# Both layer norms of an encoder layer: standardising moved from the vector engine to the scalar engine, with new instruction orders

## The diff under test

The subtraction of the mean and the multiplication by `rstd`, one DVE instruction per sequence and norm on a 128x256 tile in SBUF, become one ACT instruction with a scale and an offset per token. The offset is made of two small new instructions of 128x2 elements per norm and group: DVE negates the mean, POOL multiplies it by `rstd`. The steps of all five queues (SP, PE, ACT, DVE, POOL) are put in new orders, some of them an iteration earlier or later, and the dense products get other banks.

```diff
-BANK = {"xT": 1, "zT": 0, "v": 2, "q": 1, "cT": 0, "f1_0": 0, "k": 0, "f1_1": 1, "f1_2": 2, "f1_3": 1,
-        "wo": 0, "f2": 2}
+BANK = {"xT": 2, "zT": 0, "v": 1, "q": 1, "cT": 0, "f1_0": 1, "k": 0, "f1_1": 2, "f1_2": 0, "f1_3": 0,
+        "wo": 1, "f2": 2}
...
             def iteration(it):                       # PE
                 scores(it, 0)
+                ff_down(it - 3, 2)
                 z_transpose(it - 2)
+                probs_transpose(it - 1, 5)
+                scores(it, 1)
                 ff_down(it - 3, 3)
-                probs_transpose(it - 1, 5)
-                q_project(it + 1)
-                scores(it, 1)
...
+            def standardise(n, u, g, s_of, s_z):     # ACT
+
+                act.wait_ge(s_of, g + 1)
+                for b in range(GB):
+                    nc.scalar.activation(u[:, b, :], u[:, b, :], ACT.Identity, bias=offset[:, n, b:b + 1],
+                                         scale=rstd[:, n, b:b + 1]).then_inc(s_z, 1)
...
             def iteration(it):                       # ACT
...
                 take_probsT(it, 2)
+                norm2(it - 3)
+                exponentials(it, 6)
                 c_hi(it + 2)
-                exponentials(it, 6)
-                x_hi(it + 2)
                 take_probsT(it, 3)
+                q_hi(it + 2)
+                norm1(it - 1)
                 exponentials(it, 7)
                 z_hi(it - 1)
                 take_probsT(it, 4)
                 exponentials(it + 1, 0)
...
                 dve.wait_ge(s_mv, GB * (g + 1))      # DVE, moments
+                need(dve, s_of, g)
                 nc.vector.tensor_scalar(var_eps[:, n, :], mv[:, n, :, 1], LN_EPS, None, ALU.add).then_inc(s_ve, 1)
-
-            def standardise(n, u, g, s_rs, s_z):
-
-                dve.wait_ge(s_rs, g + 1)
-                for b in range(GB):
-                    nc.vector.tensor_scalar(u[:, b, :], u[:, b, :], mv[:, n, b, 0:1], rstd[:, n, b:b + 1],
-                                            ALU.subtract, ALU.mult).then_inc(s_z, 1)
+                nc.vector.tensor_scalar(neg_mean[:, n, :], mv[:, n, :, 0], -1.0, None, ALU.mult).then_inc(s_ve, 1)
...
             def rstd1(g):                            # POOL; rstd2 likewise
                 if exists(g):
-                    pool.wait_ge(s_ve1, g + 1)
+                    pool.wait_ge(s_ve1, 2 * (g + 1))
                     need(pool, s_z1, GB * g)
                     nc.gpsimd.tensor_tensor(rstd[:, 0, :], var_eps[:, 0, :], neg_half[:], ALU.pow).then_inc(s_rs1, 1)
+                    pool.wait_ge(s_rs1, g + 1)
+                    nc.gpsimd.tensor_tensor(offset[:, 0, :], neg_mean[:, 0, :], rstd[:, 0, :], ALU.mult).then_inc(s_of1, 1)
```

More of the change, by code:

```diff
@@ L31 @@
 ITERATIONS = range(-3, NG + 5)
-BANK = {"xT": 1, "zT": 0, "v": 2, "q": 1, "cT": 0, "f1_0": 0, "k": 0, "f1_1": 1, "f1_2": 2, "f1_3": 1,
-        "wo": 0, "f2": 2}
-HELD_BY = {"q": ("xT", 0), "f1_1": ("q", -3), "f1_3": ("f1_1", 0), "xT": ("f1_3", 4), "zT": ("cT", -3),
-        "f1_0": ("zT", 0), "k": ("f1_0", 3), "wo": ("k", -2), "cT": ("wo", 3), "v": ("f2", 3),
-        "f1_2": ("v", -2), "f2": ("f1_2", 0)}
+BANK = {"xT": 2, "zT": 0, "v": 1, "q": 1, "cT": 0, "f1_0": 1, "k": 0, "f1_1": 2, "f1_2": 0, "f1_3": 0,
+        "wo": 1, "f2": 2}
+HELD_BY = {"f1_1": ("f2", 1), "xT": ("f1_1", 4), "f2": ("xT", -4), "zT": ("cT", -3), "k": ("zT", 3),
+        "f1_2": ("k", -3), "f1_3": ("f1_2", 0), "cT": ("f1_3", 4), "f1_0": ("q", -3), "v": ("f1_0", 2),
+        "wo": ("v", -1), "q": ("wo", 3)}
 TAKES = {"q": KC, "k": KC}
@@ L125, in encoder_layer @@
         rstd = sb("rstd", [P, 2, GB])
+        neg_mean = sb("neg_mean", [P, 2, GB])
+        offset = sb("offset", [P, 2, GB])
         ps_scores = [psum(f"ps_scores{i}", [P, 4, S]) for i in range(2)]
@@ L174, in encoder_layer @@
         s_rs1 = sem("rstd1_ready")
+        s_of1 = sem("offset1_ready")
         s_z1 = sem("z1_ready")
@@ L181, in encoder_layer @@
         s_rs2 = sem("rstd2_ready")
+        s_of2 = sem("offset2_ready")
         s_z2 = sem("z2_ready")
@@ L275, in iteration @@
             def iteration(it):
+                store(it - 4)
+                spill_k(it + 1, 1)
+                stack_k(it + 1, 0)
+                stack_k(it + 1, 1)
+                next_x(it + 3)
                 next_c(it + 3)
[L277 to L280, removed]
+                load_residual(it)
+                stack_q(it + 2, 0)
+                spill_k(it + 2, 0)
                 stack_q(it + 2, 1)
[L282 to L285, removed]
             load_weight(0)
@@ L485, in iteration @@
                 scores(it, 2)
+                ff_up(it - 2, 1)
+                k_project(it + 1)
+                probs_transpose(it - 1, 7)
+                scores(it, 3)
                 v_project(it)
[L487 to L490, removed]
+                x_transpose(it + 2)
                 probs_transpose(it, 0)
+                ff_up(it - 2, 2)
                 scores(it, 4)
                 attend(it - 1)
-                ff_up(it - 2, 2)
                 probs_transpose(it, 1)
                 scores(it, 5)
+                probs_transpose(it, 2)
+                ff_up(it - 2, 3)
+                scores(it, 6)
                 out_project(it - 1)
-                ff_up(it - 2, 3)
-                probs_transpose(it, 2)
-                scores(it, 6)
                 ff_down(it - 2, 0)
@@ L503, in iteration @@
                 c_transpose(it + 2)
-                x_transpose(it + 2)
                 scores(it, 7)
+                q_project(it + 2)
                 ff_down(it - 2, 1)
                 probs_transpose(it, 4)
-                ff_down(it - 2, 2)
             for it in ITERATIONS:
@@ L594, in att_hi, with norm1, norm2 @@
                       .then_inc(s_hi["att"], 1)
+            def standardise(n, u, g, s_of, s_z):
[3 more added lines that the diff above has]
+                                         scale=rstd[:, n, b:b + 1]).then_inc(s_z, 1)
+            def norm1(g):
+                if exists(g):
+                    standardise(0, u1, g, s_of1, s_z1)
+            def norm2(g):
+                if exists(g):
+                    standardise(1, u2, g, s_of2, s_z2)
             def iteration(it):
[L597 to L600, removed]
+                h_hi(it - 2, 1)
+                k_hi(it + 1)
                 exponentials(it, 2)
                 take_probsT(it - 1, 7)
-                k_hi(it + 1)
+                x_hi(it + 2)
                 exponentials(it, 3)
+                h_hi(it - 2, 2)
+                take_probsT(it, 0)
                 att_hi(it - 1)
-                h_hi(it - 2, 1)
-                take_probsT(it, 0)
-                h_hi(it - 2, 2)
                 exponentials(it, 4)
@@ L621, in iteration @@
                 exponentials(it + 1, 0)
-                q_hi(it + 2)
+                take_probsT(it, 5)
+                exponentials(it + 1, 1)
+                h_hi(it - 1, 0)
+                take_probsT(it, 6)
             for it in ITERATIONS:
@@ L756, in statistics, with moments @@
                     nc.vector.bn_stats(stats[:, n, b, :], u[:, b, :]).then_inc(s_st, 1)
-            def moments(n, g, s_st, s_mv, s_ve):
+            def moments(n, g, s_st, s_mv, s_ve, s_of):
                 dve.wait_ge(s_st, GB * (g + 1))
@@ L791, in norm1_moments @@
                 if exists(g):
[L792 to L796, removed]
+                    moments(0, g, s_st1, s_mv1, s_ve1, s_of1)
             def norm2_sum(g):
@@ L812, in norm2_moments @@
                 if exists(g):
[L813 to L817, removed]
+                    moments(1, g, s_st2, s_mv2, s_ve2, s_of2)
             def iteration(it):
[L820 to L829, removed]
-                norm2_moments(it - 3)
[L831 to L835, removed]
+                reciprocals(it, 1)
+                h_full(it - 2, 1)
+                k_lo(it + 1)
+                maxima(it, 3)
+                norm2_moments(it - 3)
+                reciprocals(it, 2)
                 take_v(it)
-                maxima(it, 3)
-                reciprocals(it, 2)
-                norm2(it - 3)
                 maxima(it, 4)
-                k_lo(it + 1)
                 reciprocals(it, 3)
+                h_full(it - 2, 2)
                 att_lo(it - 1)
-                h_full(it - 2, 1)
                 maxima(it, 5)
-                h_full(it - 2, 2)
+                x_lo(it + 2)
+                reciprocals(it, 4)
+                maxima(it, 6)
+                h_full(it - 2, 3)
                 norm1_sum(it - 1)
-                reciprocals(it, 4)
                 norm1_stats(it - 1)
-                h_full(it - 2, 3)
-                maxima(it, 6)
                 reciprocals(it, 5)
@@ L854, in iteration @@
                 maxima(it, 7)
+                reciprocals(it, 6)
+                c_lo(it + 2)
+                maxima(it + 1, 0)
+                q_lo(it + 2)
+                z_lo(it - 1)
```

(26 more changed lines are left out.)

## What the kernel has to compute

```python
def layer_norm(x, g, b):
    mu = jnp.mean(x, axis=-1, keepdims=True)
    var = jnp.mean(jnp.square(x - mu), axis=-1, keepdims=True)
    return (x - mu) * jax.lax.rsqrt(var + LN_EPS) * g + b
...
q = (query @ Wq + bq).reshape(b, s, N_HEADS, D_K).transpose(0, 2, 1, 3)
k = (key @ Wk + bk).reshape(b, s, N_HEADS, D_K).transpose(0, 2, 1, 3)
v = (values @ Wv + bv).reshape(b, s, N_HEADS, D_K).transpose(0, 2, 1, 3)
scores = jnp.einsum('bhqd,bhkd->bhqk', q, k) / jnp.sqrt(jnp.float32(D_K))
scores = jnp.where(j < i, scores, NEG_INF)        # query i sees keys j < i
attn = jax.nn.softmax(scores, axis=-1)
attn = attn.at[:, :, 0, :].set(0.0)
ctx = jnp.einsum('bhqk,bhkd->bhqd', attn, v).transpose(0, 2, 1, 3).reshape(b, s, d)
x = layer_norm(query + ctx @ Wo + bo, ln1_g, ln1_b)
ffn = jax.nn.relu(x @ W1 + b1) @ W2 + b2
out = layer_norm(x + ffn, ln2_g, ln2_b)
```

## Where the time went without the edit

| | |
|---|---|
| time, median of 3 runs | 1766.06 us (1765.77 to 1766.79) |
| profiled execution, its own time | 1769.79 us |
| its span | 1768.0 us |
| PE (matmul) busy | 1690.4 us, 96% |
| DVE (VectorE) busy | 1529.6 us, 87% |
| ACT (ScalarE) busy | 1418.4 us, 80% |
| POOL (GpSimd) busy | 1362.2 us, 77% |
| mean granted TensorE clock | 0.987 of full speed |

### One profiled run, no edit

One profiled execution on the slowest core, in us unless ns is written; L12 is line 12 of the kernel. 1 busy time (PEld: TensorE's weight loads), 2 busy tenths in 40 slices (PEclk: granted clock), 3 DMA queues, 4 the chain that ended last, 5 costly groups with the idle time before them and its releaser, 6 DMA issues.

```text
span 1768.0 us, 54149 instructions
## 1 busy us (share of the span) xinstructions
PE 1690.4 (96%) x17184; PEld 1651.3 (93%) x17184; DVE 1529.6 (87%) x6744; ACT 1418.4 (80%) x5633; POOL 1362.2 (77%) x1230
## 2 busy tenths in 40 slices
PE   4799999999999999999999999999999999999997
PEld 4699999999999999999999999999999999999996
DVE  6688888888888888888888888888888888888885
ACT  2788888888888888888888888888888888888882
POOL 2477887887887887887887787787777777777886
PEclk8799999999999999999999999999999999999999
DMA  6664464564564564554554564564664663554530
GB/s 173 128 130 117 110 136 116 109 136 115 111 136 114 111 138 111 113 132 117 114 131 112 119 133 107 122 132 106 124 132 106 124 131 106 125 130 106 127 67 25
DMA packets 202619, 209.09 MB, mean 118 GB/s; under 512 B 26976, under 2 KB 177504, under 8 KB 202336
## 3 DMA queue, kind: packets, MB, share of 16 engines
q1 hardware_dynamic: 202336, 205.63, 51.5%
HBM read 104.87 MB, written 50.33 MB: 88 GB/s over the span
## 4 chain that ended last, share of the span: by engine, by line
PE 79%; DVE 15%; DMA 2%; POOL 2%; SPq 1%; issue 1%; POOLq 0%; ACT 0%; DVEq 0%; ACTq 0%
PE ps_dense L340 30%; PE ps_dense L350 20%; PE ps_probsT L455 11%; DVE u L770 8%; PE ps_att L469 6%; PE ps_scores L445 6%; PE ps_dense L323 5%; DVE ps_scores L670 3%; DVE cT L678 2%; DVE negmax L670 1%; SPq L234 1%; DMA k_stack<-k_spill 1%; POOL hT L890 1%; DMA k_spill<-kT 1%; DVE probs L637 0%
## 5 line engine op out<-in xcount | busy, mean ns | idle before, releaser
L524 ACT ACTIVATE probs<-ps_scores,negmax 128x128 f32<-128x128 f32 x2048 | 731.2, 391 | 13.0 <-DVE negmax L670 12.7
L882 POOL TENSOR_TENSOR probs<-probs,recip 128x512 f32<-128x512 f32 x512 | 537.3, 1050 | 251.0 <-DVE recip L664 251.0
L670 DVE CUSTOM_DVE_ANT_0 ps_scores<-ps_scores,mask 128x128 f32<-128x128 f32 x2048 | 531.1, 321 | 151.0 <-PE ps_scores L445 148.8
L524 ACT ACTIVATION_READ_ACCUMULATOR probs<-ps_scores,negmax 128x1 f32 x2048 | 475.4, 232 | 0.0
L890 POOL TENSOR_TENSOR hT<-h_f,hT 128x512 fp32r<-128x512 f32 x256 | 331.8, 1296 | 124.6 <-DVE h_f L740 124.6
L340 PE MATMUL ps_dense<-zT,w 128*128 128x256 f32 x3072 | 419.4, 286 | 2.1 <-DVE h_f L740 2.0
L350 PE MATMUL ps_dense<-w,hT 128*128 128x256 f32 x3072 | 417.2, 285 | 0.6 <-POOL hT L890 0.4
L340 PEld LDWEIGHTS ps_dense<-zT,w 128*128 128x128 f32 x3072 | 383.1, 189 | 14.9 <-issue 14.7
L350 PEld LDWEIGHTS ps_dense<-w,hT 128*128 128x128 f32 x3072 | 382.4, 189 | 0.9 <-issue 0.9
L536 ACT ACTIVATE probsT<-ps_probsT 128x508 f32<-128x508 f32 x512 | 318.1, 622 | 0.8 <-PE ps_probsT L455 0.8
L455 PE MATMUL ps_probsT<-ident,probs 128*128 128x128 f32 x2048 | 308.6, 274 | 0.1
(11 more groups left out here) (74 smaller groups left out, 2301.5 us busy)
## 6 DMA issues: line engine op xcount, KB each, us to landing
q_stack<-qT SPq DMA_DIRECT2D x768, 64.0 KB, 2.4
k_stack<-k_spill SPq DMA_DIRECT2D x384, 128.0 KB, 4.6
k_spill<-kT SPq DMA_DIRECT2D x128, 256.0 KB, 3.4
x_tok<-in_x_dram SPq DMA_DIRECT2D x64, 256.0 KB, 3.2
c_tok<-in_ctx_dram SPq DMA_DIRECT2D x64, 256.0 KB, 3.0
x_res<-in_x_dram SPq DMA_DIRECT2D x64, 256.0 KB, 3.2
out_dram<-o_tok SPq DMA_DIRECT2D x64, 256.0 KB, 2.1
probsT<-in_L_xattn_W_dram SPq DMA_DIRECT2D x1, 1024.0 KB, 7.9
```

Of the source, the lines that this page charges most:

```text
L524: last = nc.scalar.activation(probs[:, m % 4, i, :], ps_scores[m % 2][:, i, :], ACT.Exp, bias=negmax[:, m % 4, i:i + 1], scale=-1.0, accum ...
L670: last = nc.vector.tensor_tensor_reduce(ps_scores[m % 2][:, i, :], ps_scores[m % 2][:, i, :], mask[:], -1.0, -MASKED, ALU.add, ALU.min, ac ...
L882: nc.gpsimd.tensor_tensor(probs[:, m % 4], probs[:, m % 4], recip[:, m % 4, :].unsqueeze(2).broadcast_to([P, 4, S]), ALU.mult)\
```

## Forecast, written ahead of the run

TensorE was taken as the bound, at 26.06 of 26.57 us; of at most 32.6 us of idle time to win, a quarter stays behind: 1766 - 24 = 1742 us, range 1730 to 1770 us.

## On the chip

The edit saved 2.5% of the run time.

The changed kernel takes 1723.65 us (1722.11 to 1725.23, four runs) against 1766.17 us (1765.77 to 1766.79, four runs): 42.5 us less, a ratio of 0.9753 with a 95% interval of 0.9741 to 0.9765. The direction was forecast; the size was not, and the time lies under the range of 1730 to 1770 us. From 140 to 1640 us the granted clock is 1.00 of full speed before and after, so it plays no part there; over the first 80 us it is 0.79 and 0.83, and over the whole span 0.987 and 0.989.

What follows compares the result with a forecast made beforehand.

Steps and rivals of the forecast that it cites:

- TensorE bounds the kernel, and its idle time before the transposes is what can be won.: TensorE, busy 26.06 of 26.57 us, stays the bound; its idle time before the first norm's transposes, 32.6 us, can be won.
- At most 32.6 us, which gives 1733 us.: TensorE's wait before the first norm's transposes, 0.51 us in each of 64 iterations, caps the gain, giving 1733 us.
- A quarter of the gain stays behind, since ACT is 92% busy.: Waits remain in the new orders, with ACT 92% busy before the exponentials; a quarter of the gain is lost, giving 1742 us.
- The prices of the parts: Per iteration: DVE about 20.1 us, ACT 24.0 with 470 ns per standardising, POOL at most 22.5 with products at most 0.70 each.
- The way to the other side: ACT's unit 7 exponentials wait behind standardising needing DVE and POOL: iteration about 27.0 us, near 1795 us; slower, chance 0.22.

## Review

### Why the direction was right and the size was wrong

**The main cause.** In the kernel before, TensorE stood still once in nearly every iteration (61 times) in front of the transposes of the first norm's output, with 0.52 us shown as idle, because the standardised tile was not there at their turn. The new order of TensorE's queue puts a feed-forward product between the first scores of the iteration and these transposes, so that the tile is there in time. Swapping just two calls on TensorE in the old kernel, so that a feed-forward product stands ahead of the transposes, gave 1725.0 us from 1767.2; the changed kernel gave 1723.7. Putting the transposes of the changed kernel 1.4 us earlier again gave 1750.0 us. Moving the standardising to ACT without new orders gave 1763.9 us, and the new orders with the standardising left on DVE gave 1721.8 us. So the order is what counts. Once it has that slack, the move in the change's title is worth nothing that these runs can tell apart from zero (1724.6 us with the swap and the move, 1725.0 with the swap alone); without it, the move is worth 0.2%. With the transposes put back early, 16 us of the gain stayed, as the stops were shorter there, 0.25 us of idle time each; no run says which of the other new orders, or the move, shortened them.

Why the tile was late in the kernel before can be read from the timeline around one stop:

```profile
900.87 1.03 POOL L882 TENSOR_TENSOR probs<-probs,recip 128x512 f32<-128x512 f32 x1
...
900.95 2.39 DVE L770 TENSOR_SCALAR u<-u,mv,rstd 128x256 f32<-128x256 f32 x2
...
901.87 1.31 POOL L935 TENSOR_TENSOR o_tok<-o_tok,be_row 128x512 f32<-128x512 f32 x1
```

The two standardising instructions take 2.39 us here, where the shortest such pairs take 0.73, and end at 903.34, 0.16 us after the second of two POOL products that run beside them. Placing these products elsewhere in POOL's queue might have brought the tile in time too; no run tried it.

**"TensorE bounds the kernel, and its idle time before the transposes is what can be won."** Right as to the engine and the place. TensorE is now busy in the whole iteration, and the wait fell from 32.6 to 1.7 us. What was to end the wait was not worked out: the prediction laid the late tile to DVE's full queue and did not separate the move from the new orders. The move alone left 28.2 of the 32.6 us, and with the two calls swapped the wait was 0.4 us while DVE was fuller than before. That the direction came out right is owed to the orders, and to that extent it was luck.

**"At most 32.6 us, which gives 1733 us."** This is the term that failed. The idle time was taken as the full price of the stops. By the starts of the same steps, from the first scores of an iteration to the next scores, a stop costs 0.72 us: 4.66 us with it, 3.94 without. The profile shows 0.52 of them as idle and books 0.20 as busy time of the matmuls around the gap. The kernel before stopped there 61 times, and 61 x 0.72 = 44 us, as an estimate, is close to the 42.2 us that swapping the two calls won and to the 42.5 of the change. The pages of the profile agree: for the same 17184 matmuls, busy time fell by 18.6 us beside 29.1 us of idle time. The surplus is not a fixed share of the idle time: with the transposes put back early, 57 stops with 14.1 us of idle time lengthened the span by 27.9 us, or 0.24 us each beyond the idle time. The Trainium skill, "TensorE: Matmul & The Clock Gate", section "Step-by-step: what each phase is for", has the draining of one matmul overlap the filling for the next; the rows agree, as the products beside the stop overlap by 0.17 us only where there is no stop. Its section "Single matmul latency" puts the constant of a single bf16 matmul at full clock at about 166 ns; taken as an estimate of what a stop adds to these fp32r products, it is near the 0.20 us measured.

**"A quarter of the gain stays behind, since ACT is 92% busy."** Wrong. The prediction expected that a nearly full scalar engine would make TensorE wait again. ACT is at 23.86 of 25.76 us, 93%, and its queue holds nothing back: the transposes wait 1.7 us for it in the whole run. In the kernel with the two calls swapped, DVE was busy for 24.33 of 25.82 us, 94%, and did no harm either. A busy share did not tell whether an engine delays TensorE; the moment at which one tile comes did. With the two mistakes in one direction, the sum came out at 1742 us where 1723.7 was measured.

**The prices of the parts.** DVE was put at 20.1 us per iteration and has 20.32; ACT at 24.0 and has 23.86. One standardising on ACT was put at 470 ns, after a copy out of PSUM of the same shape, and the profile has 656; in the timeline two in a row take 1.12 to 1.18 us, as they overlap, and so the sum for ACT came out all the same. The new products on POOL take 195 ns each, under the bound of 0.70 us. With TensorE busy in the whole iteration, none of this sets its length.

**The way to the other side.** The rival forecast was that unit 7's exponentials wait behind a standardising that waits for POOL. ACT waited 3.0 us in the whole run for the first norm's offset (8.1 for the second's), so it did not happen. But the order of ACT's queue did matter when only the move was made, which gained 3 us: there the copies of x and of a probability tile stand ahead of the standardising and run without a pause before it, the transposes start 0.05 us after the tile is finished, and the wait is 28.2 us.

### What to carry to other kernels

When the bounding engine stops once per iteration for one tile, look first for an independent step of its own queue to put ahead of the consumer; here swapping two calls did what moving work to another engine did not. Price a stop by starts of the same steps with and without it, not by the idle time that the profile shows: here a short stop of TensorE cost 0.72 us for 0.52 shown. When work is put back or moved in an in-order queue, the place decides: the same instruction on DVE gave 1767.2 us ahead of a copy that frees a PSUM bank, and 1721.8 us a few steps later.

### What the runs showed of the hardware

The standardising on DVE, one 128x256 instruction from SBUF to SBUF, takes from 385 to 1417 ns in the kernel before. The timeline of the kernel with the new orders, standardising on DVE and the second norm placed later shows a short and a long pair of these instructions, and what POOL does beside them:

```profile
899.35 0.73 DVE L770 TENSOR_SCALAR u<-u,mv,rstd 128x256 f32<-128x256 f32 x2
899.52 0.78 POOL L905 TENSOR_TENSOR rstd<-var_eps,neg_half 128x2 f32<-128x2 f32 x1
...
900.27 1.03 POOL L882 TENSOR_TENSOR probs<-probs,recip 128x512 f32<-128x512 f32 x1
...
900.96 1.80 DVE L770 TENSOR_SCALAR u<-u,mv,rstd 128x256 f32<-128x256 f32 x2
901.27 1.33 POOL L930 TENSOR_TENSOR o_tok<-u,g_row 128x512 f32<-128x512 f32 x1
```

Beside a product of two columns the pair takes 0.73 us, beside POOL's 128x512 products 1.80 us; the long pair ends at 902.76, 0.16 us after the last of these products, as the one of 2.39 us does in the kernel before. The mean of the instruction so depends on its place: 675 ns here, 989 in the kernel before. The Trainium skill, "SBUF — State Buffer", section "SBUF: two separate sides", says that DVE and GpSimd share one port pair under an exclusive lock, which a DVE instruction in a two-port mode (or, against a GpSimd instruction that reads SBUF, one with two inputs there) or a GpSimd instruction holds for its whole length, and that ACT never waits for it. The long pairs agree with such a lock. The short one does not agree that any GpSimd instruction holds it throughout: it ends at 900.08 in the middle of POOL's two-column product (899.52 to 900.30) and is not lengthened, as far as POOL's times, which are rough, can tell. The ACT instruction of the same shape keeps within 584 and 693 ns in the changed kernel, as the page has it. That the lock is what lengthens the DVE instruction, and that this instruction is of the kind that takes it, was not tried by itself.
